# A sort by one-hot products: VectorE's long passes cut into parts, one product written in place

## The chip, the cores and the metric

The kernel runs on one core of one Trainium2 chip (trn2). The metric is the device time of one execution in microseconds (us): 20743.57 us is the median of three runs, which lie between 20735.52 and 20745.73 us. One further execution was taken under the hardware profiler, and all rows below are from it.

The engines are called TensorE (PE in the rows, and PEld for its weight loads), VectorE (DVE), ScalarE (ACT), GpSimd (POOL) and SyncE (SP).

## The reference

The program is one forward pass of a graph network with 6250 nodes of 128 features and 206250 edges: four layers with a norm and a residual sum around each, in turn an attention layer over the edges in both directions, a layer that sums the features of neighbours, an attention layer over the edges in one direction, and an attention layer with features on the edges. Cut to its frame:

```
edge_index = stack([src, dst])
h = relu(layernorm(x));  x = x + gat_both_ways(h, edge_index, ...)
h = relu(layernorm(x));  x = x + complement_of_neighbour_sum(h, src, dst, ...)
h = relu(layernorm(x));  x = x + gat(h, edge_index, ...)
h = relu(layernorm(x));  x = x + attention_with_edges(h, edge_attr_128, edge_attr_128_n2, edge_index, ...)
```

All of them need sums, maxima and softmaxes over the edges that share a node. The kernel therefore first sorts the edges by the block of 128 nodes that their node belongs to: once by target and once by source. Only these two sorts are touched here.

## The kernel before

`program` calls `bucket_edges` twice: with the tag `t_` (edges by target, F = 3 numbers for each edge) and with the tag `s_` (edges by source, F = 5). Each call is a phase of its own; everything else in the program comes after them or between them and does not overlap them.

In `bucket_edges` the 206250 edges lie as 128 partitions by TC = 1612 columns, and are worked in NS = 26 steps of W = 62 columns. There are BK = 50 blocks of nodes. A first loop counts how many edges each partition has for each block in each step, and tables made from these counts say to which place each edge goes: `steps`, `local` and `moves`. The second loop, `place(i, h)` (L427 to L471), runs the 26 steps as 13 passes of two halves, h = 0 and 1. This is what a step does on VectorE, in order:

- `hot` (L431, made by the helper at L347): a one-hot of 50 blocks by 62 columns in bf16, 3100 elements in a partition. L432 sets the first column of each block in `delta` from `steps`.
- L433 and L437 build `above`, 16 by 50 elements, which says how far the step's groups of places move.
- L436, a scan: `state` is the running sum of `hot` and `delta` over all 3100 elements, so that an edge's own entry holds its place.
- L440, the product of `state` and `hot`, written to `ranked` with the two axes exchanged: the input goes by block and then by column, the output by column and then by block, so that successive writes lie 50 f32 apart.
- L441 sums `above` into `lift`. L443 sums `ranked` over the blocks, which then lie side by side, into `pos_f`, one place for each of 62 columns.
- L445 makes `to_f`, the rows of DRAM to which the step's results go. Ahead of it VectorE waits for `s_placed`: ScalarE must have taken the `to_f` of the step before.
- L447 to L452 split the place into row and column numbers. L456 makes `col_hot` (31 by 64 by 2 in bf16) and L459 `row_hot` (31 by 128 by 2), and L465 makes `load`, FV products of `col_hot` with the numbers to be carried (FV = 3 in the target sort, 4 in the source sort).

TensorE then runs 62 matmuls (L270), which put each edge's numbers in its place. ScalarE copies `to_f` to `to` (L288) and the matmuls' result to `send` (L290), and GpSimd issues 16 indirect DMAs a step (L247, PQ = 16) that scatter `send` to the rows in `to`. `to` and `send` have two buffers, one for each half h, and ahead of L288 ScalarE waits until the DMAs that last used that half have landed (`s_scat`). So a step's addresses can't be taken before the scatter of two steps earlier is done, and VectorE stands at L445 until they are.

Nothing is scheduled by a planner: each engine runs its instructions in the order in which the code writes them, with the waits written out. `st.wait()` waits until all counted instructions of VectorE before it are done; instructions with no such line between them follow each other with no wait.

## Time and profile before

| | us |
|---|---|
| median of three runs | 20743.57 |
| the profiled execution | 20737.12 |
| its span in the profile | 20735.4 |
| VectorE busy in the span | 14251.3 (69%) |
| GpSimd busy in the span | 12646.1 (61%) |
| TensorE busy in the span | 13309.1 (64%) |

The shares are means over stages that have little to do with each other. The two sorts lie at the start of the span, before 2800 us, and for them the timeline and the groups of that stretch are what to read. A row of the timeline gives the start in us from the span's start, the duration in us, the engine, the line, the operation and its tiles, and in brackets how long the engine was idle before and what ended that. GpSimd's time in DMA_INDIRECT is the time in which it makes the descriptors of a scatter, not that of the transfer.

### The profile page before, as it was taken

Reading aid. Unit: us, or ns where it says so; the run is one execution under the profiler, and the core shown is the slowest. Engines: PE = TensorE matmul, PEld = TensorE weight load, DVE = VectorE, ACT = ScalarE, POOL = GpSimd, SP = SyncE. Lnnn points to the kernel's source line nnn. Section 1 sums busy time; section 2 is a strip of 40 time slices with the busy share of each in tenths; the row PEclk is TensorE's granted clock in tenths of the full one; section 3 lists DMA queues with packets and bytes.
Section 4 is the critical chain, followed back from the end, with each engine's and each line's share of the span. In section 5 each row is a group of like instructions: output and inputs, shape, how many; then the busy total and the mean of one; then the engine's idle time right before and its main releaser. Section 6 shows DMA issues by size and latency. Waiting matters only on the chain. (4 is left out here: it accounts for less than half of the span.)

```text
span 20735.4 us, 370774 instructions
## 1 busy us (share of the span) xinstructions
PE 13309.1 (64%) x97628; PEld 12654.6 (61%) x97628; DVE 14251.3 (69%) x43839; ACT 6833.5 (33%) x18828; POOL 12646.1 (61%) x11989
## 2 busy tenths in 40 slices
PE   0102237777767777634444677776788888888887
PEld 0101127777757777633333577775788888888887
DVE  8869848888758888711111588886677777777775
ACT  0000115555535555400000355554233333333332
POOL 3855846666646666477775466664555555555553
PEclk8555669989878999855555799997888888888887
DMA  0000022212332112421113222123211111111114
GB/s 6 1 19 1 2 44 49 48 48 48 46 44 48 48 48 48 43 53 51 51 51 34 46 48 48 48 48 30 45 40 41 41 40 40 41 41 40 41 40 33
DMA packets 498614, 822.79 MB, mean 40 GB/s; under 512 B 281806, under 2 KB 316964, under 8 KB 497188
## 3 DMA queue, kind: packets, MB, share of 16 engines
q0 software_dynamic: 382976, 756.79, 17.8%
q1 hardware_dynamic: 114724, 58.22, 2.1%
q14 instruction: 879, 7.20, 0.1%
q8 instruction: 35, 0.57, 0.0%
HBM read 782.78 MB, written 31.46 MB: 39 GB/s over the span
## 5 line engine op out<-in xcount | busy, mean ns | idle before, releaser
L1686 DVE CUSTOM_DVE_ANT_0 e_junk<-e_spread_ps,e_far 128x512 bf16<-128x512 f32 x3712 | 2520.1, 689 | 1173.2 <-PE e_spread_ps L1608 1041.3
L1484 POOL DMA_INDIRECT e_krow<-in_edge_attr,e_idx x1856 | 1804.7, 972 | 2103.7 <-PE e_row_ps L1573 1346.9
L615 POOL DMA_INDIRECT e_rows<-table,e_idx x1856 | 1843.7, 993 | 1229.3 <-issue 552.8
L1608 PE MATMUL e_spread_ps<-ident,e_score 128*128 128x128 f32 x14848 | 2506.7, 303 | 42.6 <-DVE e_gmax L1686 41.9
L615 POOL DMA_INDIRECT e0f_rows<-table,e0f_idx x1856 | 1811.7, 976 | 1173.8 <-issue 557.3
L615 POOL DMA_INDIRECT e0b_rows<-table,e0b_idx x1856 | 1841.9, 992 | 1108.7 <-issue 550.1
L1161 POOL DMA_INDIRECT e_rows<-h_rows,e_idx x1856 | 1812.2, 976 | 753.6 <-issue 487.4
L1484 POOL DMA_INDIRECT e_vrow<-in_edge_attr_n,e_idx x1856 | 1752.6, 944 | 565.6 <-issue 504.7
L1608 PEld LDWEIGHTS e_spread_ps<-ident,e_score 128*128 128x128 f32 x14848 | 2020.5, 158 | 73.0 <-DVE e_gmax L1686 72.2
L1186 PE MATMUL e_sum_ps<-e_rows,e_hot 128*128 128x128 f32 x3712 | 958.2, 440 | 1512.0 <-DMA e_rows<-h_rows,e_idx 1501.1
L1186 PEld LDWEIGHTS e_sum_ps<-e_rows,e_hot 128*128 128x128 f32 x3712 | 826.5, 328 | 1643.6 <-issue 1523.6
L734 DVE CUSTOM_DVE_ANT_0 e0f_junk<-e0f_es_ps,e0f_far 128x512 bf16<-128x512 f32 x1856 | 1204.5, 685 | 144.1 <-ACT e0f_far L645 96.2
L734 DVE CUSTOM_DVE_ANT_0 e0b_junk<-e0b_es_ps,e0b_far 128x512 bf16<-128x512 f32 x1856 | 1205.4, 686 | 117.5 <-ACT e0b_far L645 93.9
L734 DVE CUSTOM_DVE_ANT_0 e_junk<-e_es_ps,e_far 128x512 bf16<-128x512 f32 x1856 | 1205.1, 686 | 116.8 <-ACT e_far L645 92.9
L1211 DVE TENSOR_TENSOR gat_acc<-gat_acc,e_sum_ps 128x128 f32 x464 | 133.3, 287 | 1657.5 <-PE e_sum_ps L1186 1657.5
L247 POOL DMA_INDIRECT source_quads<-s_send,s_to x416 | 895.5, 2153 | 475.3 <-ACT s_send L290 344.6
L247 POOL DMA_INDIRECT target_quads<-t_send,t_to x416 | 878.3, 2111 | 462.0 <-ACT t_send L290 331.3
L1616 PE MATMUL e_misc_ps<-e_new,e_hot_t 128*128 128x8 f32 x3712 | 508.0, 263 | 906.1 <-DVE e_new L1702 906.1
L1616 PEld LDWEIGHTS e_misc_ps<-e_new,e_hot_t 128*128 128x128 f32 x3712 | 465.6, 197 | 994.5 <-DVE e_new L1702 994.5
L705 PE MATMUL e_sum_ps<-e_rows,e_hot 128*128 128x132 f32 x3712 | 600.9, 310 | 675.2 <-DVE e_rows L773 674.9
L705 PE MATMUL e0b_sum_ps<-e0b_rows,e0b_hot 128*128 128x132 f32 x3712 | 605.7, 312 | 659.2 <-DVE e0b_rows L773 658.9
L705 PE MATMUL e0f_sum_ps<-e0f_rows,e0f_hot 128*128 128x132 f32 x3712 | 622.0, 318 | 621.3 <-DVE e0f_rows L773 620.7
(488 smaller groups left out, 36636.6 us busy)
## 6 DMA issues: line engine op xcount, KB each, us to landing
e0f_rows<-table,e0f_idx POOLq DMA_INDIRECT x1856
e0b_rows<-table,e0b_idx POOLq DMA_INDIRECT x1856
e_rows<-h_rows,e_idx POOLq DMA_INDIRECT x1856
e_rows<-table,e_idx POOLq DMA_INDIRECT x1856
e_krow<-in_edge_attr,e_idx POOLq DMA_INDIRECT x1856
e_vrow<-in_edge_attr_n,e_idx POOLq DMA_INDIRECT x1856
target_quads<-t_send,t_to POOLq DMA_INDIRECT x416
source_quads<-s_send,s_to POOLq DMA_INDIRECT x416
```

What stands on the lines that cost most here:

```text
L247: nc.gpsimd.indirect_dma_start(quads[:, :], bass.IndirectOffsetOnAxis(ap=to[:, h, t:t + 1], axis=0), send[:, h, t, :], None).then_inc(s_sc ...
L615: nc.gpsimd.indirect_dma_start(rows[:, r, j, :], None, table[:, :], bass.IndirectOffsetOnAxis(ap=idx[:, r, j:j + 1], axis=0)).then_inc(s_r ...
L705: mm = pe.matmul(sum_ps[:, :], hot[:, r % U, j, :], rows[:, r, j, 0:ROW], start=(j == 0), stop=(j == G - 1))
L734: nc.vector.tensor_tensor_reduce(junk[:, h, :], es_ps[:, h, :], far[:, r % U, :], 1.0, -2 * FAR, ALU.add, ALU.max, gmax[:, h:h + 1]).then_ ...
L1161: nc.gpsimd.indirect_dma_start(rows[:, r, j, :], None, table[:, :], bass.IndirectOffsetOnAxis(ap=idx[:, r, j:j + 1], axis=0)).then_inc(s_r ...
L1186: mm = pe.matmul(sum_ps[:, r, 0:D], hot[:, r, j, :], rows[:, r, j, :], start=(j == 0), stop=(j == G - 1))
L1211: nc.vector.tensor_tensor(acc_b, acc_b, sum_ps[:, r, 0:D], ALU.add).then_inc(s_add, 1)
L1484: nc.gpsimd.indirect_dma_start(ring[:, r % 2, j, :], None, t[:, :], bass.IndirectOffsetOnAxis(ap=idx[:, r, j:j + 1], axis=0)).then_inc(s[r ...
L1608: mm = pe.transpose(spread_ps[:, h % 2, j * P:(j + 1) * P], score[:, r % 2, j, h:h + 1].to_broadcast([P, P]), const["ident"][:, :])
L1616: mm = pe.matmul(new_ps[:, j, :], hot_t[:, r % 2, j * P:(j + 1) * P], new[:, r % 2, :], start=True, stop=True)
L1686: nc.vector.tensor_tensor_reduce(junk[:, h % 2, :], spread_ps[:, h % 2, :], far[:, r % 2, :], 1.0, -2 * FAR, ALU.add, ALU.max, gmax[:, h:h ...
```

## The change

The scan (L436) and the product (L440) are done in five parts of ten blocks, 620 elements each. `col_hot` and each product into `load` are done in two parts, of 16 and 15 of the 31 pairs of columns, and `row_hot` in four, of 8, 8, 8 and 7. As each part of the scan now starts from zero, the tables are built so that at every tenth block `steps` holds the place itself and not the difference to the block before. `ranked` is gone: the product overwrites `state`, with both axes in the same order, and the sum over blocks (L443 before) reads `state` with its axes exchanged, so that successive reads lie 62 f32 apart. Waits between the operations are as before. The first argument of `st.enter` is only the count of instructions in a pass.

```diff
--- before.py
+++ after.py
@@ -163,6 +163,9 @@
     F = 5 if numbered else 3
     RW = QS * F
     FV = F - 1 if numbered else F
+
+    CB, CC = 10, 16
+    parts_b, parts_c, parts_r = -(-BK // CB), -(-(W // 2) // CC), -(-(W // 2) // (CC // 2))
     with Phase(nc) as ctx:
         sb, pb, sem = memory(nc, ctx, tag)
         key_i = sb("key_i", [P, TC], I32)
@@ -176,7 +179,6 @@
         count = sb("count", [P, NS, BK], BF16)
         state = sb("state", [P, BK * W])
         delta = sb("delta", [P, BK * W])
-        ranked = sb("ranked", [P, W, BK])
         steps = sb("steps", [P, NS, BK])
         local = sb("local", [P, NS, BK])
         moves = sb("moves", [P, NS, BK])
@@ -407,10 +409,12 @@
                     st.did(nc.vector.scalar_tensor_tensor(flat(t2)[:, lo:hi], flat(local[:, :, :])[:, lo:hi], float(QS),
                                                           sums[:, 1, k, 0:hi - lo], ALU.mult, ALU.add))
                 st.wait()
-                st.did(nc.vector.tensor_scalar(steps[:, :, 0], t2[:, :, 0], -1.0, None, ALU.add))
                 st.did(nc.vector.tensor_tensor(steps[:, :, 1:BK], t2[:, :, 1:BK], t2[:, :, 0:NB], ALU.subtract))
                 st.wait()
                 st.did(nc.vector.tensor_tensor(steps[:, :, 1:BK], steps[:, :, 1:BK], count[:, :, 0:NB], ALU.subtract))
+                st.wait()
+                for b in range(0, BK, CB):
+                    st.did(nc.vector.tensor_scalar(steps[:, :, b], t2[:, :, b], -1.0, None, ALU.add))
                 st.did(nc.vector.memset(delta[:, :], 0.0))
                 st.did(nc.vector.memset(gb_f[:, 1, :], 0.0))
                 for b in range(NB - 1):
@@ -433,14 +437,19 @@
                     st.did(nc.vector.tensor_tensor(above[:, :, :], units[:, :].unsqueeze(2).to_broadcast([P, PQ, BK]),
                                                    of(local).unsqueeze(1).to_broadcast([P, PQ, BK]), ALU.is_ge))
                     st.wait()
-                    st.did(nc.vector.tensor_tensor_scan(state[:, :], flat(hot[:, :, :]), delta[:, :], 0.0, ALU.add, ALU.add))
+                    for b in range(0, BK, CB):
+                        part = slice(b * W, min(BK, b + CB) * W)
+                        st.did(nc.vector.tensor_tensor_scan(state[:, part], flat(hot[:, :, :])[:, part], delta[:, part], 0.0,
+                                                            ALU.add, ALU.add))
                     st.did(nc.vector.tensor_tensor(above[:, :, :], above[:, :, :],
                                                    of(moves).unsqueeze(1).to_broadcast([P, PQ, BK]), ALU.mult))
                     st.wait()
-                    st.did(nc.vector.tensor_tensor(ranked[:, :, :].rearrange("p w b -> p b w"), state_v, hot[:, :, :], ALU.mult))
+                    for b in range(0, BK, CB):
+                        part = slice(b, min(BK, b + CB))
+                        st.did(nc.vector.tensor_tensor(state_v[:, part, :], state_v[:, part, :], hot[:, part, :], ALU.mult))
                     st.did(nc.vector.tensor_reduce(lift[:, :], above[:, :, :], AX.X, ALU.add))
                     st.wait()
-                    st.did(nc.vector.tensor_reduce(pos_f[:, :], ranked[:, :, :], AX.X, ALU.add))
+                    st.did(nc.vector.tensor_reduce(pos_f[:, :], state_v.rearrange("p b w -> p w b"), AX.X, ALU.add))
                     dve.wait_ge(s_placed, i * 2 + (h + 1))
                     nc.vector.tensor_tensor(to_f[:, :], lift[:, :], units[:, :], ALU.add).then_inc(s_to, 1)
                     st.wait()
@@ -452,26 +461,37 @@
                     st.did(nc.vector.tensor_copy(pq[:, :, :], pq_i[:, :, :]))
                     st.wait()
                     dve.wait_ge(s_moved, i * 2 + (h + 1))
-                    wide = [P, W // 2, P, 2]
-                    nc.vector.tensor_tensor(col_hot[:, :, :, :], lanes_2[:, 0:64, :].unsqueeze(1).to_broadcast([P, W // 2, 64, 2]),
-                                            pq[:, 1, :].rearrange("p (c k) -> p c k", k=2).unsqueeze(2).to_broadcast([P, W // 2, 64, 2]),
-                                            ALU.is_equal).then_inc(s_col, 1)
-                    st.did(nc.vector.tensor_tensor(row_hot[:, :, :, :], lanes_2[:, :, :].unsqueeze(1).to_broadcast(wide),
-                                                   pq[:, 0, :].rearrange("p (c k) -> p c k", k=2).unsqueeze(2).to_broadcast(wide),
-                                                   ALU.is_equal))
+                    def hots(part, side, lanes):
+                        v = pq[:, side, :].rearrange("p (c k) -> p c k", k=2)[:, part, :]
+                        wide = [P, part.stop - part.start, lanes, 2]
+                        return (lanes_2[:, 0:lanes, :].unsqueeze(1).to_broadcast(wide), v.unsqueeze(2).to_broadcast(wide), ALU.is_equal)
+
+                    for c in range(0, W // 2, CC):
+                        part = slice(c, min(W // 2, c + CC))
+                        mm = nc.vector.tensor_tensor(col_hot[:, part, :, :], *hots(part, 1, 64))
+                        if part.stop == W // 2:
+                            mm.then_inc(s_col, 1)
+                        else:
+                            st.did(mm)
+                    for c in range(0, W // 2, CC // 2):
+                        part = slice(c, min(W // 2, c + CC // 2))
+                        st.did(nc.vector.tensor_tensor(row_hot[:, part, :, :], *hots(part, 0, P)))
                     dve.wait_ge(s_col, i * 2 + (h + 1))
                     for f in range(FV):
                         v = piece[:, f, bass.ds(i * (2 * W) + h * W, W)].rearrange("p (c k) -> p c k", k=2)
-                        mm = nc.vector.tensor_tensor(load[:, :, f, :, :], col_hot[:, :, :, :],
-                                                     v.unsqueeze(2).to_broadcast([P, W // 2, 64, 2]), ALU.mult)
-                        if f == FV - 1:
-                            mm.then_inc(s_payload, 1)
-                        else:
-                            st.did(mm)
+                        for c in range(0, W // 2, CC):
+                            part = slice(c, min(W // 2, c + CC))
+                            mm = nc.vector.tensor_tensor(load[:, part, f, :, :], col_hot[:, part, :, :],
+                                                         v[:, part, :].unsqueeze(2).to_broadcast([P, part.stop - part.start, 64, 2]),
+                                                         ALU.mult)
+                            if f == FV - 1 and part.stop == W // 2:
+                                mm.then_inc(s_payload, 1)
+                            else:
+                                st.did(mm)
                     st.wait()
 
                 with dve.Fori(0, HALF) as i:
-                    st.enter(i, 2 * (13 + FV - 1))
+                    st.enter(i, 2 * (13 - 3 + 2 * parts_b + parts_r + (parts_c - 1) + FV * parts_c - 1))
                     for h in range(2):
                         place(i, h)
                     st.leave(HALF)
```

Only VectorE's stream changes. On it, in one step of the target sort, the scan, the product and the sum stood like this before (`t_` is the tag of the target sort; L55 is the instruction that prepares a wait):

```order
L436 SCALAR_TENSOR_TENSOR t_state<-t_hot,t_delta 128x3100
L437 REGISTER_ALU
L437 TENSOR_TENSOR t_above<-t_above,t_moves 128x800
L55 REGISTER_ALU
L440 TENSOR_TENSOR t_ranked<-t_state,t_hot 128x50x62
L441 TENSOR_REDUCE t_lift<-t_above 128x16
L55 REGISTER_ALU
L443 TENSOR_REDUCE t_pos_f<-t_ranked 128x62
```

and now, at the same place of VectorE's stream:

```order
L442 SCALAR_TENSOR_TENSOR t_state<-t_hot,t_delta 128x620 x5
L444 REGISTER_ALU
L444 TENSOR_TENSOR t_above<-t_above,t_moves 128x800
L55 REGISTER_ALU
L449 TENSOR_TENSOR t_state<-t_state,t_hot 128x620 x5
L450 TENSOR_REDUCE t_lift<-t_above 128x16
L55 REGISTER_ALU
L452 TENSOR_REDUCE t_pos_f<-t_state 128x62
```

Nothing has changed places: two instructions have become five each, and the product's and the sum's operand is `state`.

At the end of the same step VectorE made the one-hots and the load before in five instructions (ISA and REGISTER_ALU rows set addresses):

```order
L456 TENSOR_TENSOR t_col_hot<-t_lanes,t_pq 128x3968
L459 TENSOR_TENSOR t_row_hot<-t_lanes,t_pq 128x7936
L465 REGISTER_ALU
L465 TENSOR_TENSOR t_load<-t_col_hot,t_piece 128x31x128
L465 ISA
```

and now in twelve, of which the load's first two stand here for six:

```order
L471 TENSOR_TENSOR t_col_hot<-t_lanes,t_pq 128x2048
L471 TENSOR_TENSOR t_col_hot<-t_lanes,t_pq 128x1920
L478 TENSOR_TENSOR t_row_hot<-t_lanes,t_pq 128x2048 x3
L478 TENSOR_TENSOR t_row_hot<-t_lanes,t_pq 128x1792
L484 REGISTER_ALU
L484 TENSOR_TENSOR t_load<-t_col_hot,t_piece 128x16x128
L484 ISA
L484 TENSOR_TENSOR t_load<-t_col_hot,t_piece 128x15x128
L484 ISA
```

The order is kept; no wait stands between the parts of one operation.

## Rows read from the trace of the kernel before

**Rows 1.** Groups of instructions by line, both sorts: busy us, mean ns | idle before, releaser

```profile
L247 POOL DMA_INDIRECT target_quads<-t_send,t_to x416 | 878.3, 2111 | 462.0 <-ACT t_send L290 331.3 <-issue 130.3 <-ACT t_to L288 0.3
...
L445 DVE TENSOR_TENSOR t_to_f<-t_lift,t_units 128x16 f32<-128x16 f32 x26 | 4.5, 173 | 108.8 <-ACT t_to L288 108.8
...
L445 DVE TENSOR_TENSOR s_to_f<-s_lift,s_units 128x16 f32<-128x16 f32 x26 | 4.5, 172 | 78.9 <-ACT s_to L288 78.9
```

**Rows 2.** Timeline of one late step, target sort: start us, us, engine, line, operation [idle before]

```profile
773.82 1.77 DVE L347 TENSOR_TENSOR t_hot<-t_lanes_w,t_key_block 128x3100 bf16<-128x3100 bf16 x1
...
799.80 0.17 DVE L445 TENSOR_TENSOR t_to_f<-t_lift,t_units 128x16 f32<-128x16 f32 x1 [5.49 <-ACT t_to L288]
...
813.47 1.76 DVE L347 TENSOR_TENSOR t_hot<-t_lanes_w,t_key_block 128x3100 bf16<-128x3100 bf16 x1
```

**Rows 3.** Timeline of the first three steps, target sort, VectorE and GpSimd

```profile
321.94 6.49 DVE L465 TENSOR_TENSOR t_load<-t_col_hot,t_piece 128x3968 bf16<-128x3968 bf16 x3
...
328.35 1.77 DVE L347 TENSOR_TENSOR t_hot<-t_lanes_w,t_key_block 128x3100 bf16<-128x3100 bf16 x1
...
336.67 2.06 POOL L247 DMA_INDIRECT target_quads<-t_send,t_to  x1 [331.33 <-ACT t_send L290]
...
351.97 4.29 DVE L459 TENSOR_TENSOR t_row_hot<-t_lanes,t_pq 128x7936 bf16<-128x7936 bf16 x1
...
356.17 6.49 DVE L465 TENSOR_TENSOR t_load<-t_col_hot,t_piece 128x3968 bf16<-128x3968 bf16 x3
...
357.39 1.83 POOL L247 DMA_INDIRECT target_quads<-t_send,t_to  x1 [0.31 <-issue]
...
362.58 1.76 DVE L347 TENSOR_TENSOR t_hot<-t_lanes_w,t_key_block 128x3100 bf16<-128x3100 bf16 x1
...
365.37 6.62 DVE L436 TENSOR_TENSOR_SCAN t_state<-t_hot,t_delta 128x3100 f32<-128x3100 bf16 x1
...
365.48 7.28 POOL L247 DMA_INDIRECT target_quads<-t_send,t_to  x1 [0.30 <-issue]
...
373.06 6.50 POOL L247 DMA_INDIRECT target_quads<-t_send,t_to  x1 [0.30 <-issue]
...
379.87 0.95 POOL L247 DMA_INDIRECT target_quads<-t_send,t_to  x1 [0.30 <-issue]
...
396.72 1.77 DVE L347 TENSOR_TENSOR t_hot<-t_lanes_w,t_key_block 128x3100 bf16<-128x3100 bf16 x1
...
397.94 1.38 POOL L247 DMA_INDIRECT target_quads<-t_send,t_to  x1 [0.30 <-issue]
```

**Rows 4.** VectorE's groups by line and shape, target sort: busy us, mean ns

```profile
L436 DVE TENSOR_TENSOR_SCAN t_state<-t_hot,t_delta 128x3100 f32<-128x3100 bf16 x26 | 172.0, 6616 | 0.9
...
L379 DVE TENSOR_TENSOR_SCAN t_state<-t_moves,t_state 128x1300 f32<-128x1300 f32 x1 | 2.9, 2865 | 0.0
...
L440 DVE TENSOR_TENSOR t_ranked<-t_state,t_hot 128x3100 f32<-128x3100 f32 x26 | 154.8, 5954 | 0.9
...
L413 DVE TENSOR_TENSOR t_steps<-t_steps,t_count 128x1274 f32<-128x1274 f32 x1 | 1.5, 1485 | 0.0
...
L393 DVE TENSOR_TENSOR t_groups<-t_last,t_groups 128x50 f32<-128x50 f32 x1 | 0.2, 210 | 0.0
...
L399 DVE TENSOR_TENSOR t_state<-t_delta,t_local 128x1300 f32<-128x1300 f32 x1 | 2.6, 2600 | 0.0
...
L443 DVE TENSOR_REDUCE t_pos_f<-t_ranked 128x62 f32<-128x3100 f32 x26 | 87.9, 3382 | 0.9
```

**Rows 5.** Timeline: first and last instruction of the target sort's loop

```profile
294.25 1.77 DVE L347 TENSOR_TENSOR t_hot<-t_lanes_w,t_key_block 128x3100 bf16<-128x3100 bf16 x1 [0.24 <-DVE target_groups L421]
...
1344.64 0.96 POOL L247 DMA_INDIRECT target_quads<-t_send,t_to  x1 [0.30 <-issue]
```

**Rows 6.** Timeline: first and last instruction of the source sort's loop

```profile
1675.07 1.77 DVE L347 TENSOR_TENSOR s_hot<-s_lanes_w,s_key_block 128x3100 bf16<-128x3100 bf16 x1 [0.24 <-DVE source_groups L421]
...
2749.57 0.96 POOL L247 DMA_INDIRECT source_quads<-s_send,s_to  x1 [0.30 <-issue]
```

## The prediction

> **What bounds the kernel now.** The page's shares are means over stages, so I went to the stretch that the change touches, the two sorts, and read the groups by line there first. The costliest is GpSimd's: in the target sort its 416 indirect DMAs take 2111 ns each, and VectorE stands 108.8 us at L445 in that sort and 78.9 us in the other, each time for ScalarE's copy of the addresses [rows 1], which itself waits for the scatter of two steps earlier. So late in a sort GpSimd's descriptors set the pace. The timeline of a late step shows it: from one `hot` to the next 813.47 - 773.82 = 39.65 us, of which 5.49 us is VectorE's wait at L445 [rows 2]. Early in the sort, before GpSimd has a backlog, a step is 396.72 - 362.58 = 34.14 us, and VectorE has no gap in it [rows 3].
>
> Why GpSimd is slow is in the same early step [rows 3]. A DMA that falls in the sums (L441, L443) takes 0.95 us (the row at 379.87), and the next starts 0.30 us later: 1.26 us each. One that starts 0.11 us into the scan takes 7.28 us and ends at 372.76, 0.77 us after the scan (365.37 + 6.62 = 371.99). One in the product takes 6.50 us. One that starts in the first of the three load products takes 1.83 us: its end, 359.22, is 0.91 us behind the start of the second (356.17 + 6.41/3 = 358.31). So a DMA that meets an operation of VectorE with two operands in SBUF gets through where that operation hands over to the next, some 0.9 us behind that start; one can pass at each such boundary, if the boundaries are 0.9 + 0.3 = 1.2 us apart. Between the DMAs at 365.48 and 397.94 there are ten others: 12 in a step of 34.14 us, where 16 are needed. The last four run free, while VectorE waits: 4 x 1.26 = 5.0 us, and 34.14 + 5.0 = 39.2, near the 39.65 seen.
>
> **The change, part by part.** First VectorE's own time in a step, as spacing from one start to the next.
>
> What one more instruction costs: `row_hot`, 7936 elements, takes 356.17 - 351.97 = 4.20 us to the next start and a load product, 3968, takes 6.41/3 = 2.137 us [rows 3], so 0.520 ns for an element and 0.07 us for the instruction. The two scans agree: (6616 - 2865)/1800 = 2.084 ns for an element, 3100 of them 6.46 us [rows 4], which leaves 0.16 us of busy time, about half of which lies under the next start. I take 0.07 us. Parts added: scan 4, product 4, `col_hot` 1, `row_hot` 3, load 3 (4 in the source sort): 15 (16), so +1.05 us (+1.1 us). The upper bound is 0.16 us for each, if nothing overlapped: +2.4 us.
>
> The product loses its exchanged output. L413 and L393, products or differences in f32 that run along memory (L413 is in place with a bf16 second operand, as the new one is), give (1485 - 210)/1224 = 1.04 ns for an element; 3100 are 3.2 us, against 5.95 us busy for L440 [rows 4]. That is -2.55 us, beside the parts' starts counted above.
>
> The sum now reads with a step of 62 f32. No sum in the trace does that. The lower bound is the sum as it is, 3.38 us. The nearest row for a read with a step is L399, whose first input steps by 26 f32: 1300 elements in 2.60 us, 2.0 ns each; and L440, whose output steps by 50 f32, needs 1.9 [rows 4]. From both, (5954 - 2600)/1800 = 1.86 ns for an element, whether the step is in the read or the write. By that the sum over 3100 elements takes as long as L440 did, 5.95 us: +2.57 us. I take this one. The bound above is twice that addition, +5.1 us, since no row shows more than one such step in an operation's path; it would put 134 us on the sum below.
>
> Together: 34.14 + 1.05 - 2.55 + 2.57 = 35.2 us for a step of the target sort; the source sort has one more load product (2.14 us) and one more part: 37.4 us. By its own work VectorE becomes some 1 us slower in a step. The gain must come from the wait at L445.
>
> GpSimd's side, by the boundary rule. Scan parts are 620 x 2.084 + 0.07 = 1.36 us apart, over 1.2, so each boundary passes one DMA: 5 where there was 1. Product parts are 620 x 1.04 + 0.07 = 0.72 us apart, so every second passes one: 2 to 3 where there was 1. The sums and the small operations behind them leave 5.95 + about 1.9 us without a long two-operand pass: 6 where there were 4. Parts of `col_hot`, `row_hot` and the load are 2048 x 0.520 + 0.07 = 1.13 us apart, just under 1.2: every second passes one, 1 + 2 + 3 where there were 1 + 1 + 3. With `hot`'s own that is 20 or 21 in a step of 35.2 us. Needed are 16. Even if the 1.13 us parts passed one less, GpSimd keeps up, so the wait at L445 goes, and what is late next is nothing on GpSimd's side: VectorE's own passes set the step. TensorE's matmuls and ScalarE's copies lie beside the next step's passes as before.
>
> The sort's end: behind VectorE's last load come the matmuls, the copy and the last 16 DMAs. From the first payload to the first DMA it was 336.67 - 328.35 = 8.3 us [rows 3], and 16 free DMAs are 20.2 us: 28.5 us (some 4 us more, an estimate, in the source sort with its wider matmuls).
>
> Target sort: 294.25 + 26 x 35.2 + 28.5 = 1238 us, against the last DMA's end at 1344.64 + 0.96 = 1345.6 [rows 5]: -108 us. Source sort: 1675.07 + 26 x 37.4 + 32.5 = 2680, against 2749.57 + 0.96 = 2750.5 [rows 6]: -70 us. Four more small writes of `steps` and one more wait, once in a sort, cost under 1 us. All that follows is shifted and not changed. Sum: -178 us on the profiled execution's 20737.1, or 20559. The median of the timed runs is 6.5 us above that execution: 20565 us.
>
> A rule of the Trainium skill speaks against this. SBUF — State Buffer, section "Who interferes with whom": an operation of VectorE with two SBUF inputs and a GpSimd operation that reads SBUF exclude each other, and whichever was issued first holds the shared port for its whole instruction. By it a DMA that gets in at a boundary would keep VectorE's next part waiting. The trace agrees with the first half: the DMAs are held for the whole of a pass. For the second half it shows nothing so far: the three load products take 6.41 us from start to start with no DMA about (321.94 to 328.35) and 6.41 us with one passing at each boundary (356.17 to 362.58) [rows 3].
>
> **The rivals.**
>
> The sum's stepped read costs nothing. For it: it reads one operand only, and no sum here was measured that way. Against: L399's read and L440's write cost the same. GpSimd still has 16 (some 19 in a step). Then -2.57 x 52 = -134 us more: 20431 us.
>
> The parts do not help GpSimd as counted, because nothing passes between parts that follow without a wait. Against: it does between the load products, which have no wait between them. Then 12 DMAs and 2 more in the longer sum, and two run free in VectorE's wait: 35.2 + 2.5 = 37.7 us, about 1.9 us under 39.65 in each of 52 steps: -100 us, some 20645. Near it lies the case in which the starts of the parts cost 0.16 us each: 15.5 x 0.09 x 52 = 73 us back, 20638.
>
> GpSimd holds VectorE, as the rule above has it: at each boundary where a DMA gets in, the next part starts only when the DMA is through. The place is the ten or so boundaries a step outside the sums, the price up to 0.85 us each: 35.2 + 8.5 = 43.7 us, 4 us over 39.65, and 52 x 4 = +210 us: 20950. It makes the kernel slower from 4.4/10 = 0.44 us a boundary. Against it stand the 6.41 us with and without DMAs.
>
> No change at all would need the waits at L445 to come back for another reason, with 4.4 us in a step; I see none.
>
> **How the numbers follow.** The forecast, 20565, has 0.62, with 20525 to 20610 as its own range; the cheap sum, 20431, 0.15; less help or dearer parts, 20638 to 20645, 0.12; no change 0.03; GpSimd holding VectorE 0.08. The range of 8 in 10 takes in the first three: 20425 to 20700, and its upper end also the sum's bound above (20565 + 134). A measurement of this kernel can tell about 0.2%, 41 us, from no change; faster by more than that are the first three, 0.89; within it 0.03; slower 0.08.
>
> **What would show it.** In the changed profile the wait of L454 (L445 before) for ScalarE should be all but gone, and GpSimd's 416 DMAs should take 1.1 to 1.5 us in the mean, since some still meet a part. Steps should be 35.2 and 37.4 us all through the loop. The scan parts should be 1.45 us busy and 1.36 apart, the product parts 0.8 and 0.72, the sum at L452 5.95 us. If L452 is at 3.4, the first rival is right; if the wait at L454 stays with DMAs as long as a whole scan, the second; if the parts are farther apart where a DMA passes than where none does, the third. The forecast is wrong if any of these terms is off by more than 1 us in a step.

## The result, and the profile after

The changed kernel takes 20361.99 us (median; 20359.46 to 20365.14) where the kernel before takes 20739.54 on the same chip: a ratio of 0.9818, 95% interval 0.9801 to 0.9835. It is 378 us faster, and 178 had been forecast; the time lies below the range. Profiled execution against profiled execution, 20359.46 - 20737.12 = -377.7 us.

Where the time went, by places in the program that both traces have: the target sort's last DMA ends 1345.6 - 1236.5 = 109 us earlier [rows 5], the source sort's 2750.5 - 2570.6 = 180 us earlier [rows 6], so 71 us more. The other 198 us come behind the sorts, where not one line was changed. The last DMAs of the two sorts:

```profile
1235.53 0.96 POOL L249 DMA_INDIRECT target_quads<-t_send,t_to  x1 [0.31 <-issue]
...
2569.67 0.96 POOL L249 DMA_INDIRECT source_quads<-s_send,s_to  x1 [0.30 <-issue]
```

**The sorts.** Groups by line, five of the target sort and one of the source sort (busy us, mean ns | idle before, releaser):

```profile
L249 POOL DMA_INDIRECT target_quads<-t_send,t_to x416 | 552.9, 1329 | 678.3 <-ACT t_send L292 555.3 <-issue 115.6 <-ACT t_to L290 7.3
...
L442 DVE TENSOR_TENSOR_SCAN t_state<-t_hot,t_delta 128x620 f32<-128x620 bf16 x130 | 177.1, 1429 | 0.9
L452 DVE TENSOR_REDUCE t_pos_f<-t_state 128x62 f32<-128x3100 f32 x26 | 154.5, 5944 | 0.9
L449 DVE TENSOR_TENSOR t_state<-t_state,t_hot 128x620 f32<-128x620 f32 x130 | 95.2, 798 | 0.9
...
L454 DVE TENSOR_TENSOR t_to_f<-t_lift,t_units 128x16 f32<-128x16 f32 x26 | 4.3, 165 | 0.0
...
L454 DVE TENSOR_TENSOR s_to_f<-s_lift,s_units 128x16 f32<-128x16 f32 x26 | 4.3, 165 | 0.0
```

GpSimd's DMA fell from 2111 to 1329 ns, and the 108.8 and 78.9 us that VectorE stood ahead of the addresses are 0.0 in both sorts [rows 1]. The in-place product is down to 5 x 0.798 us and the stepped sum up to 5.944 [rows 4]. One late step, VectorE and GpSimd (start us, us, engine, line, operation [idle before]):

```profile
786.18 1.76 DVE L349 TENSOR_TENSOR t_hot<-t_lanes_w,t_key_block 128x3100 bf16<-128x3100 bf16 x1
...
788.98 6.81 DVE L442 TENSOR_TENSOR_SCAN t_state<-t_hot,t_delta 128x620 f32<-128x620 bf16 x5
...
795.53 1.02 POOL L249 DMA_INDIRECT target_quads<-t_send,t_to  x1 [9.51 <-ACT t_send L292]
...
814.75 6.69 DVE L484 TENSOR_TENSOR t_load<-t_col_hot,t_piece 128x2048 bf16<-128x2048 bf16 x6
814.96 1.83 POOL L249 DMA_INDIRECT target_quads<-t_send,t_to  x1 [0.30 <-issue]
817.10 1.90 POOL L249 DMA_INDIRECT target_quads<-t_send,t_to  x1 [0.30 <-issue]
...
821.36 1.76 DVE L349 TENSOR_TENSOR t_hot<-t_lanes_w,t_key_block 128x3100 bf16<-128x3100 bf16 x1
```

From `hot` to `hot` it is 821.36 - 786.18 = 35.18 us instead of 39.65 [rows 2], and now GpSimd stands, 9.51 us in this step, for the payload: VectorE's own passes set the step.

**Behind the sorts.** Five edge stages follow. The windows run from the first row gather to the last in each (us of the stage, busy us with instructions of PE, PEld, DVE, ACT, POOL, then PE's granted clock, the DMA share, GB/s); the third, 2400.5 and 2395.6 us, is left out. First the kernel before:

```profile
3009.00:5735.00 2726.00, 2101.97 (x16492) 2066.08 (x16492) 2248.59 (x9155) 1548.44 (x4594) 1810.72 (x1855) 0.90 0.25 48
5965.00:8686.00 2721.00, 2061.68 (x16495) 2024.69 (x16496) 2248.04 (x9155) 1552.36 (x4589) 1841.22 (x1856) 0.91 0.25 48
...
11609.00:14325.00 2716.00, 2040.42 (x16497) 2002.16 (x16498) 2250.28 (x9157) 1556.99 (x4589) 1843.01 (x1856) 0.91 0.25 48
14578.00:20546.00 5968.00, 5019.08 (x38731) 4901.90 (x38732) 4298.25 (x13357) 1823.82 (x4152) 3552.56 (x3707) 0.90 0.17 41
```

The changed kernel:

```profile
2830.00:5534.00 2704.00, 2084.78 (x16493) 2047.29 (x16493) 2248.95 (x9155) 1553.52 (x4589) 1822.99 (x1855) 0.90 0.25 49
5762.00:8270.00 2508.00, 2024.15 (x16498) 1985.69 (x16499) 2250.83 (x9159) 1557.34 (x4589) 1848.07 (x1855) 0.94 0.26 51
...
11195.00:13980.00 2785.00, 2048.55 (x16495) 2011.34 (x16496) 2254.16 (x9155) 1555.06 (x4590) 1841.84 (x1856) 0.90 0.24 47
14233.00:20168.00 5935.00, 5003.42 (x38727) 4886.34 (x38728) 4326.30 (x13356) 1822.13 (x4152) 3550.90 (x3707) 0.90 0.18 41
```

The same instructions, on VectorE the same busy time within 0.7%, and yet the second stage is 213 us shorter, the first 22, the fifth 33, the third 5, and the fourth 69 us longer. Why stands in VectorE's waits and on the queue that brings instructions, here in the second stage (`e0b_`). The wait in the kernel before (engine, what waits <- for what: us in total, times, longest):

```profile
DVE e0b_za L760 <- issue: 251.7, 55, 14.8
```

The instruction queue in the same stretch (packets, MB, share):

```profile
q14 instruction: 283, 2.32, 0.3%
```

The changed kernel's wait, and its queue:

```profile
DVE e0b_za L780 <- PE e0b_look_ps L718: 59.1, 48, 1.3
...
DVE e0b_za L780 <- issue: 9.9, 8, 1.2
```

```profile
q14 instruction: 8, 0.07, 0.0%
```

"issue" is time in which the engine waited for nothing that the profile shows. L760 (L780 after) is the first record of a pass of VectorE's loop over edge groups in `gat_edges`: 8 groups a pass, 368 instructions, 56 passes. In the kernel before it stood there in every pass, about 251.7 / 55 = 4.6 us, and in every pass about 283 / 56 = 5 packets of 2.32 MB / 283 = 8 KB came on the instruction queue. After, 8 packets came in the whole stage, and what is left at that place is 1.2 us a pass, which the profile puts down to TensorE in 48 passes and to nothing in 8. One such stand in the kernel before, beside a group inside the same pass (VectorE, timeline):

```profile
7007.03 0.17 DVE L752 TENSOR_SCALAR gat_shift<-e0b_look 128x4 f32 x1
7007.23 0.17 DVE L760 TENSOR_TENSOR e0b_za<-e0b_look_ps,e0b_rows 128x16 f32<-128x16 f32 x1
...
7012.27 0.17 DVE L752 TENSOR_SCALAR gat_shift<-e0b_look 128x4 f32 x1
7016.73 0.17 DVE L760 TENSOR_TENSOR e0b_za<-e0b_look_ps,e0b_rows 128x16 f32<-128x16 f32 x1 [4.29 <-issue]
```

Inside a pass 0.20 us lie between the two starts; across the branch back it is 4.46. The fourth stage of the changed kernel stands at two places in a pass, with 283 packets as before:

```profile
DVE e_za L780 <- issue: 251.2, 55, 14.4
DVE e_zb L783 <- issue: 79.8, 56, 5.5
```

So the theory to test: the 198 us are not work. The parts of the sorts put 84 more places into VectorE's instruction stream ahead of the edge stages, and where a loop lies in that stream decides whether its branch back waits for instructions (theory P). The rivals: something else of the change reaches the later stages (the sorted data's state in memory, the freed buffer `ranked`, the clock); and within the sorts, that only some of the parts earn their place.

### The profile page after: what moved, and what is told of

Its sections match the earlier page's. It is cut to its first block and busy times, and to the rows that moved or that the text cites. A ratio compares the mean times of both kernels' runs of the same rounds, so it can differ in the third digit from the quotient of the medians.

```text
span 20357.4 us, 371770 instructions
## 1 busy us (share of the span) xinstructions
PE 13251.8 (65%) x97628; PEld 12595.4 (62%) x97628; DVE 14339.8 (70%) x44653; ACT 6840.7 (34%) x18828; POOL 12042.8 (59%) x11989
## 5 line engine op out<-in xcount | busy, mean ns | idle before, releaser
L1206 PEld LDWEIGHTS e_sum_ps<-e_rows,e_hot 128*128 128x128 f32 x3712 | 826.3, 328 | 1638.8 <-issue 1518.7
L249 POOL DMA_INDIRECT source_quads<-s_send,s_to x416 | 606.1, 1457 | 693.9 <-ACT s_send L292 570.3
L725 PEld LDWEIGHTS e_sum_ps<-e_rows,e_hot 128*128 128x128 f32 x3712 | 506.1, 209 | 771.7 <-DVE e_rows L793 771.4
L710 PE MATMUL e0f_es_ps<-ident,e0f_rows 128*128 128x128 f32 x7424 | 978.2, 290 | 0.3 <-DVE e0f_gmax L754 0.3
```

The lines of the kernel that those rows point to most:

```text
L249: nc.gpsimd.indirect_dma_start(quads[:, :], bass.IndirectOffsetOnAxis(ap=to[:, h, t:t + 1], axis=0), send[:, h, t, :], None).then_inc(s_sc ...
L710: mm = pe.transpose(es_ps[:, h, j * P:(j + 1) * P], rows[:, r, j, ROW + h:ROW + h + 1].to_broadcast([P, P]), const["ident"][:, :])
L725: mm = pe.matmul(sum_ps[:, :], hot[:, r % U, j, :], rows[:, r, j, 0:ROW], start=(j == 0), stop=(j == G - 1))
L1206: mm = pe.matmul(sum_ps[:, r, 0:D], hot[:, r, j, :], rows[:, r, j, :], start=(j == 0), stop=(j == G - 1))
```

## The experiments

In all of them "met waits" are waits of VectorE on a semaphore that has long had its value: two of the calls below become one instruction in the built program, which takes a place and does nothing. Places are counted there, from the start of VectorE's program to the loop's first instruction, and given beyond a multiple of 128. Each run is compared with the kernel before on the same chip; on the four chips used, that kernel takes 20741 to 20768 us. Spans of a sort or a stage are from its first DMA's start to its last one's; the fifth stage gathers from two tables, so that its span ends with the second, 5 us behind its window above. Some of the expectations count the three attention stages alone: their backward stage is the second here, and their third the fourth.

**1. The kernel before, moved by 84 places.** Nothing of the change is in it.

```diff
+PAD = {'t_': 84}
...
+                for _ in range(2 * PAD.get(tag, 0)):
+                    dve.wait_ge(s_numbered, 4)
                 dve.wait_ge(s_load, 64)
```

> The kernel before with 84 waits that are already met, put into VectorE's stream of the target sort where it stands some 60 us for the edge list anyway: every later instruction of VectorE then has the place in its stream that it has in the changed kernel, and nothing else is changed. Theory P (the 200 us beyond the sorts come from where VectorE's loop over groups of edges lies in its instruction stream): the backward attention stage falls from 2721 to about 2508 us, with VectorE's 251.7 us of issue idle at L760 there gone, the third edge stage rises by about 69 us, and the sorts stay: total about 20739.5 - 200 = 20540. Rival Q (they come from something else in the change: the freed memory, the earlier end of the sorts, the scatter): the backward stage stays at 2721 and the total at 20740.

Measured: 20573.34 us against 20766.41 (0.9908, 0.9891 to 0.9924), -193 us. The sorts stayed (1006.7 and 1025.8 us, before 1008.0 and 1025.2); the stages became 2705.7, 2518.3, 2401.6, 2792.2 and 5937.7 us, those of the changed kernel within 11 us. VectorE's waits in the second and the fourth stage, with 8 and 283 instruction packets:

```profile
DVE e0b_za L763 <- issue: 11.2, 9, 1.2
...
DVE e_za L763 <- issue: 254.1, 54, 17.9
DVE e_zb L766 <- issue: 79.0, 56, 5.1
```

84 instructions that do nothing give 193 of the 198 us that were not forecast, and the fourth stage's second stand with them. That is theory P.

**2. The changed kernel, its later code a multiple of 128 from where before has it.** The same insertion, 172 met waits.

> The changed kernel with 172 such waits, so that VectorE's later instructions stand 256 places behind where they stand in the kernel before. Theory P with a period of 256 places: the edge stages are as before (2726, 2721, 2401, 2716, 5968 us) and only the sorts differ: total about 20362 + 200 = 20562, which is what the sum over the sorts gave (20565). If the period is another, or Q holds, the backward stage is not back at 2721; under Q the total stays at 20362.

Measured: 20581.94 us (0.9913, 0.9896 to 0.9929), -184 us. The sorts are those of the changed kernel (897.2 and 953.8 us), the stages those of before within 11 us: 2733.4, 2727.6, 2402.3, 2726.7, 5966.5, against 2725.5, 2720.8, 2400.5, 2715.8 and 5973.1. VectorE's wait in the second stage, again with 283 packets:

```profile
DVE e0b_za L783 <- issue: 256.4, 55, 17.6
```

The change without the luck of its place is worth 184 us; 178 had been forecast.

**3. The changed kernel, 128 places on.** 128 met waits: if only the place beyond a multiple of 128 counts, nothing happens.

> The changed kernel with 128 such waits. If what matters repeats every 128 places, all stages are as in the changed kernel: 20362. If it repeats every 256 places or more, the backward stage, which has no issue idle in the changed kernel, gets it back (about +212 us), and others may lose theirs (each about -210): 20150 to 20600. Under Q 20362.

Measured: 20392.00 us (0.9821, 0.9804 to 0.9837); stages 2708.2, 2515.6, 2400.7, 2793.5 and 5941.0. The ratio is the changed kernel's own, 0.9818. This run is the one with which the next three are compared; two of them ran on another chip, on which the kernel before takes 20768.02 us.

**4. Which parts earn their place.** Three kernels with the later code where run 3 has it: the scan and the product in parts (one-hots and load whole), the scan alone, and nothing in parts. In all three the product stays in place.

```diff
-    CB, CC = 10, 16
+    CB, CP, CC, CR = 10, 10, 31, 31      # scan and product
+    CB, CP, CC, CR = 10, 50, 31, 31      # scan alone
+    CB, CP, CC, CR = 50, 50, 31, 31      # nothing in parts
```

> The changed kernel with the scan and the product in five parts each, but the one-hots and the load whole as before, and 44 met waits that keep VectorE's later instructions at their places. Boundary theory: parts of 1.13 us pass one DMA in two, which is what the whole load product of 2.14 us passes, so they help GpSimd only at the row one-hot, and cost 7 (8) starts of 0.07 us: without them a step is 34.7 (36.8) us, GpSimd still gets through 19 or more DMAs a step, the wait for ScalarE stays gone, and the total falls by about 52 x 0.5 = 26 us to 20336. Rival: these parts are needed for GpSimd to keep pace; then VectorE's wait comes back, with 1 us or more in a step, and the total rises by 50 us or more.

> The same with the scan alone in five parts (60 met waits). Boundary theory: 18 DMAs pass in a step, which is enough; a step is VectorE's own 34.4 (36.5) us, 0.7 us less than in the changed kernel: about 40 us less, some 20350. If one needs the product's parts too, VectorE's wait comes back and it lies above 20390.

> The changed kernel with the product in place and the sum over the exchanged axes, but no operation in parts; 84 met waits keep VectorE's later instructions at the places they have in the changed kernel. Boundary theory: the longer sum lets two more DMAs through than before, 14 in a step, so two run in VectorE's wait: late steps of 34.2 + 2.5 = 36.7 us in the target sort, 37.6 in the source sort; the sorts together take about 30 us more than in the changed kernel: some 20420 where the changed kernel has 20390 on this chip. Rival (the parts are all that helps GpSimd, the product in place nothing): late steps of 39.6 and 41 us as before, some 20560.

Measured: scan and product 20368.50 us (0.9809, 0.9792 to 0.9825), scan alone 20360.62 (0.9804, 0.9787 to 0.9820), nothing 20437.10 (0.9842, 0.9826 to 0.9859), against 20392.00 with all parts: 24 and 31 us less, where 26 and 40 had been expected, and 45 more, where 30 had. Sorts, target and source: 886.1 and 940.1; 879.3 and 933.5; 941.5 and 954.8; all parts 898.9 and 954.1. The parts of one-hots, load and product only cost: 11 or 12 starts a step, by the prediction's price 11.5 x 0.07 x 52 = 42 us, and the two sorts are 19.6 + 20.6 = 40 us shorter without them (31 in the whole, since the first edge stage was 9 us longer in that run; run 6 has both kernels on one chip, and there it is 46). With nothing in parts VectorE stands for the addresses again, less than in [rows 1] (groups by line, both sorts):

```profile
L457 DVE TENSOR_TENSOR t_to_f<-t_lift,t_units 128x16 f32<-128x16 f32 x26 | 4.4, 171 | 41.5 <-ACT t_to L291 41.5
...
L457 DVE TENSOR_TENSOR s_to_f<-s_lift,s_units 128x16 f32<-128x16 f32 x26 | 4.3, 166 | 6.8 <-ACT s_to L291 6.8
```

So the product in place with its longer sum, nothing in parts, already takes 67 of the 109 us off the target sort and 70 of 71 off the source sort. The two sorts are 43 us longer than with all parts: late steps of the target sort take 37.2 us instead of the 36.7 expected. In this kernel GpSimd has work left over in every step, so its rate can be counted: before VectorE's wait comes back, 14 DMAs pass in a step of 34.2 us in the target sort, as expected, and 15 in a step of 36.4 us in the source sort, where the kernel before passes 12 and 13. With 15 of the 16 needed, the source sort is nearly over when the wait comes back, in its last four steps.

**5. Two placed kernels that missed.** The kernel before, and scan and product in parts, with met waits ahead of the first and of the second edge stage (`e0b_`), the latter by `dve.wait_ge(s_slot, 16)` in `gat_edges`.

```diff
+PAD = {'t_': 35, 'e0b_': 42}       # the kernel before
+PAD = {'t_': 123, 'e0b_': 42}      # scan and product in parts
...
                 dve.wait_ge(s_slot, 16)
+                for _ in range(2 * PAD.get(tag, 0)):
+                    dve.wait_ge(s_slot, 16)
```

> The kernel before, its sorts unchanged, with 35 met waits in the target sort and 42 at the start of the backward attention stage, so that VectorE's loop of all three attention stages over groups of edges starts at a place whose remainder by 128 is 86 or 88, near the 93 at which the changed kernel's backward stage had no issue idle. Theory P: all three stages fall to about 2510 us, from 2726, 2721 and 2716: -640 us, 20766 - 640 = 20130, a larger gain than the whole change. If the window round 93 does not reach down to 86, stages stay at 2720; if P is wrong, 20766.

> Scan and product in five parts, one-hots and load whole (20368 in the run before this), with 123 and 42 met waits that put the same three loops at remainders 86, 86 and 88. Theory P: the first stage falls from 2707 and the third from 2792 to about 2515 us: 20368 - 190 - 275 = 19900. If the window does not reach 86, the backward stage rises to 2720 and the total lies near 20570.

Measured: 20679.37 us (0.9958, 0.9942 to 0.9975) and 20474.51 (0.9860, 0.9843 to 0.9876). The first stage lost its stand in both (2515.7 and 2512.4 us, 8 packets), the second and the fourth did not: 2815.8 and 2794.8 us in the kernel before, 2813.0 and 2800.1 in the other. VectorE's waits in those two stages, kernel before:

```profile
DVE e0b_za L765 <- issue: 363.5, 55, 21.6
...
DVE e_za L765 <- issue: 196.1, 42, 16.5
DVE e_junk L739 <- issue: 67.7, 56, 4.9
```

The place 86 is free of stands in the first stage and not in the second: the limits lie a little farther on from stage to stage. What shifts them against the count, the runs do not show. But the second stand in a pass tells where a limit is, if a stand means that the loop has run into one. In the second stage both stands lie ahead of one record, 363.5 / 55 = 6.6 us a pass instead of 4.6, at 4 places behind the loop's start at 86, so the limit is at 90; in the fourth the second stand is 9 behind 95 and 16 behind 88, both 104. By these, a loop that starts a few places behind its limit should be free of stands. All places seen so far: first stage 51 and 7 stand, 86 free; second 9 and 86 stand, 93 free; fourth 11, 95 and 88 stand.

**6. All three loops placed behind their limits**, at 86, 96 and 111: the kernel before, the changed kernel, and the scan alone in parts.

```diff
+PAD = {'t_': 35, 'e0b_': 52, 'e2_': 13}      # the kernel before
+PAD = {'t_': 79, 'e0b_': 52, 'e2_': 13}      # the changed kernel
+PAD = {'t_': 11, 'e0b_': 52, 'e2_': 13}      # the scan alone
```

> The kernel before, with waits that are already met put ahead of three loops of VectorE: 35 in the target sort, 52 in the second edge stage, 13 in the fourth, so that the three loops of 368 instructions start (counted in the program) at 86, 96 and 111 beyond a multiple of 128. Theory (a loop of 368 is free of stalls only where it starts within some 16 places behind a multiple of 128 of the places that the fetch sees, and between two stages these shift by some 14 against the count): all three stages lose their stall and their 275 instruction packets each: 2505 to 2520 us each instead of 2726, 2721 and 2716, so 20767 - 3 x 208 = 20140 us (20100 to 20190). Rival (the window is another, as the two runs before that missed would allow): one or two of the stages stay at 2700 to 2815 us with 283 packets, 20350 to 20700 us.

> The changed kernel, its three loops of 368 instructions put at the same places, 86, 96 and 111 beyond a multiple of 128 (79, 52 and 13 met waits). Theory: the same three stages as in the placed kernel before, 2505 to 2520 us each, so that between the two only the sorts differ: 184 us (what the changed kernel gained where the later stages lay as before's), some 19960 us (19920 to 20010). Rival (something else of the change reaches the later stages): the difference between the two placed kernels is not 175 to 195 us, or the stages of the two differ by more than 10 us.

> The changed kernel with only the scan in parts (product, one-hots and load whole, product in place), and the three loops of 368 instructions at 86, 96 and 111 beyond a multiple of 128. Theory: the stages as in the two placed kernels, the sorts some 30 us under the changed kernel's: 19930 us (19880 to 19980), the fastest of all, about 4% under the kernel before.

Measured, against 20745.72 us: the kernel before 20081.99 (0.9682, 0.9666 to 0.9698), the changed kernel 19909.17 (0.9597, 0.9581 to 0.9613), the scan alone 19863.31 (0.9574, 0.9558 to 0.9590). The three stages in the changed kernel, placed:

```profile
2830.00:5342.00 2512.00, 2018.47 (x16497) 1979.12 (x16498) 2250.27 (x9157) 1566.07 (x4598) 1854.52 (x1856) 0.94 0.28 51
5575.00:8087.00 2512.00, 2021.19 (x16493) 1982.31 (x16494) 2250.17 (x9155) 1560.75 (x4597) 1852.54 (x1855) 0.94 0.28 51
11012.00:13521.00 2509.00, 2019.13 (x16469) 1980.30 (x16469) 2247.85 (x9149) 1558.93 (x4592) 1846.31 (x1854) 0.94 0.28 51
```

All nine stages of the three kernels take 2507 to 2512 us, with 8 packets each, and the whole program has 55 or 56 packets on that queue, where the changed kernel has 604:

```profile
q14 instruction: 56, 0.46, 0.0%
```

Between the two placed kernels lie 172.8 us, a little under the 175 to 195 expected: the sorts differ by 109.0 and 72.7, and the five later stages are together 7 us longer in the changed one, no single one by more than 5. Of the rival's two signs the first, a difference outside 175 to 195 us, is there by 2 us; the second, a stage that differs by more than 10, is not. All three times lie 11 to 18 us under the ranges expected: those had been counted from 20767 us, and on this chip the kernel before takes 20745.72. The placed kernel before gains 664 us where 627 had been expected: by the spans 636 in the three loops, and 35 in the fifth stage, which the expectation had left out. The last of the three beats both kernels of this case: 4.3% under the kernel before.

**7. What is the product in place worth once the scan is in parts?** As the last kernel, the product again with its exchanged output.

```diff
+        ranked = sb("ranked", [P, W, BK])
...
-  ...tensor_tensor(state_v[:, part, :], state_v[:, part, :], hot[:, part, :], ALU.mult)
+  ...tensor_tensor(ranked[:, :, part].rearrange("p w b -> p b w"), state_v[:, part, :], hot[:, part, :], ALU.mult)
-  ...tensor_reduce(pos_f[:, :], state_v.rearrange("p b w -> p w b"), AX.X, ALU.add)
+  ...tensor_reduce(pos_f[:, :], ranked[:, :, :], AX.X, ALU.add)
```

> The scan alone in parts: as the last kernel (scan in five parts, one-hots and load whole, the three loops at 86, 96 and 111), but the product again writes its exchanged output into a second buffer and the sum reads that along memory. By the prediction's terms VectorE's step is the same (the product 2.55 us dearer, the sum 2.57 us cheaper), and GpSimd passes 2 DMAs less in a step, since the sum has 2.5 us less in which they run free: 15.9 instead of 17.9, where 16 are needed. Theory: GpSimd just keeps up, the sorts are 4 to 10 us longer together than with the product in place, and the whole is 0 to 15 us over that kernel: in effect the product in place is worth nothing once the scan is in parts. Rival (the product in place is itself a gain, since the long product with its exchanged output holds GpSimd's DMAs 6.5 us): the sorts are 30 us or more longer, with VectorE waiting for ScalarE ahead of the addresses again.

Measured: 19863.83 us against 20740.96 (0.9575, 0.9559 to 0.9591), the same ratio as with the product in place (0.9574); the sorts 876.5 and 930.6 us, 4 us shorter together where 4 to 10 longer were expected. VectorE's own step is 0.09 us shorter here, 34.34 instead of 34.43. Once the scan is in parts, the product in place is worth nothing. GpSimd just keeps up, as expected: 16 DMAs a step, and in most steps of the target sort no pause between them. The buffer `ranked` is back in this kernel, and the three stages still take 2506 to 2513 us. No wait for addresses came back, though a DMA that starts in the product is still held, here 6.50 us (timeline, VectorE and GpSimd):

```profile
785.15 5.96 DVE L453 TENSOR_TENSOR t_ranked<-t_state,t_hot 128x3100 f32<-128x3100 f32 x1
785.31 6.50 POOL L251 DMA_INDIRECT target_quads<-t_send,t_to  x1 [0.30 <-issue]
...
811.77 6.81 DVE L446 TENSOR_TENSOR_SCAN t_state<-t_hot,t_delta 128x620 f32<-128x620 bf16 x5
811.88 2.11 POOL L251 DMA_INDIRECT target_quads<-t_send,t_to  x1 [0.30 <-issue]
814.29 1.04 POOL L251 DMA_INDIRECT target_quads<-t_send,t_to  x1 [0.31 <-issue]
815.63 1.04 POOL L251 DMA_INDIRECT target_quads<-t_send,t_to  x1 [0.30 <-issue]
```

Here DMAs pass at the scan's boundaries, one at each, and the five parts take 6.81 us; in the changed kernel's step above no DMA was about until the last part (GpSimd stood until 795.53), and they take 6.81 as well.

## Why the prediction was right, and where it was wrong

**VectorE's step: right.** 35.2 and 37.4 us were forecast. Measured are 35.18, and in the source sort 2052.59 - 2015.23 = 37.36:

```profile
2015.23 1.77 DVE L349 TENSOR_TENSOR s_hot<-s_lanes_w,s_key_block 128x3100 bf16<-128x3100 bf16 x1
2052.59 1.77 DVE L349 TENSOR_TENSOR s_hot<-s_lanes_w,s_key_block 128x3100 bf16<-128x3100 bf16 x1
```

Its terms hold one by one: scan parts 1.429 us busy (1.45 forecast), product parts 0.798 (0.8), the stepped sum 5.944 (5.95), so that the cheap sum is out. The forecast's -2.55 for the product does not follow from the two figures beside it, 3.2 and 5.95, which are 2.75 apart: it allows some 0.2 us for the instruction itself. Measured in run 4 with nothing in parts, the product in place takes 3.386 us, 2.57 less than before, so 2.55 was right. The sum eats this with 2.56 us, and run 7 shows the same in the whole kernel.

**GpSimd: right in what it decides.** The wait at the addresses is 0.0 in both sorts, DMAs take 1329 and 1457 ns. How many DMAs a step of the changed kernel could pass, 20 or 21 by the forecast, cannot be read, as GpSimd stands for payloads. But the same way of counting gave 14 for nothing in parts and 15.9 for run 7, and 14 and 16 were measured (target sort); and the two rates behind it are there: parts of the load, 1.13 us apart, pass one at every second boundary (starts at 814.96 and 817.10), and in run 7 scan parts pass one at each (814.29 and 815.63). The rule of the Trainium skill that was weighed (SBUF — State Buffer, "Who interferes with whom") holds here in one direction: GpSimd's DMAs wait for the end of VectorE's pass, 6.50 us in run 7, while VectorE's next part does not wait for a DMA that got in, 6.81 us with and without.

**The sorts: right.** -108 and -70 us forecast, -109 and -71 measured. With the later code kept where it was, or free of stands on both sides, the change is worth 184 and 173 us for the 178 forecast.

**"All that follows is shifted and not changed": wrong**, and this step alone put the time outside the range. What follows is shifted in time, and also in VectorE's instruction stream, by 84 places, and the edge stages answer to that: -22, -213, -5, +69 and -33 us, some -200 together. That the sum is a gain is luck: the fourth stage alone went the other way. The prediction put this term at nothing and set no bound on it, though the trace of the kernel before already showed the stands: there, "issue" is the largest item in VectorE's waits of three stages, 229 to 252 us each, with 283 instruction packets beside it.

A rule of the Trainium skill fits the mechanism: Runtime: NRT & Kernel Launch, "Instruction fetch mechanics", says that instructions are prefetched in sequence only, and that a taken branch whose target is not in the buffer must wait for a fetch. The runs agree in kind: the stand is at the branch back, and it comes and goes with packets on the instruction queue. In size they differ from that page's blocks of 16 KiB (256 instructions) on this queue, q14, and the measurement decides: here a packet is 8 KB, half of that, and 128 places on gives the same stages. (The other instruction queue in the traces, q8, has 35 packets of 0.57 MB, 16 KB each, in the kernel before, the changed kernel and the placed ones.)

An estimate from these numbers is that a loop of 368 = 2 x 128 + 112 touches three chunks of 128 if it starts within 16 places behind a limit, and otherwise four. With the limits read in run 5, 90 and 104, and one assumed 14 ahead of these for the first stage, 76, that agrees with every place of the runs, and the two places chosen by it for run 6, 96 and 111, were free. The times at which the packets start in the traces bear it out. In the second stage of the kernel before, a packet starts inside each of the 55 stands, 2.62 us (median) before VectorE goes on, and another 0.18 us before; the other three of a pass start 9.40, 24.63 and 39.80 us after it has gone on, so 15.2 us apart. At the pace of a pass without stands, 43.5 us for 368 instructions in the placed kernel before, 128 instructions take 15.1 us. The third packet also tells, as an estimate, where the first limit in a pass lies: 9.40 / 43.5 x 368 = 80 places behind the start at 9, so at 89; in the first stage 3.18 us behind 51, so at 78; in the fourth 11.19 us behind 11, so at 106. In the stages without stands no packet comes from one branch back to the next, but for one in a single pass of the first stage.

**Open.** Why the limits lie some 14 places farther on from stage to stage; why the first stage, with all its packets, is 22 us shorter where it starts at 7 (a pass takes 46.90 us in the median instead of 47.40 at 51); and the fifth stage, whose loop has 277 instructions. Its span was 5973 and 5966 us where it starts at 49 (the kernel before, run 2) and 5938 to 5941 at every other place tried, with 6 instruction packets in either case. That goes with the place, but no wait in the records says how.

## What to carry to other kernels

A change that adds or removes instructions moves every loop behind it on that engine; before costing the rest at nothing, look at each later loop for "issue" at the first instruction behind its branch back and for packets on the instruction queue, and give such a term both signs. Where they are there, instructions that do nothing can be worth more than the change itself: here a hundred of them (35, 52 and 13) 664 us, against 173 to 184. To free an engine that gets through only between another's long passes, cut the longest pass and stop when the waiting engine just keeps up: five parts of the scan did all of it, and every further start was a cost.

## What the runs showed of the hardware that I had not expected

Instruction fetch is not free in a loop: where 5 packets of 8 KB come in a pass of 368 instructions, VectorE stands about 4.6 us at the branch back, and 1.2 us in the placed kernels, where none come. Over 56 passes that made a stage of the kernel before 209 to 214 us longer than in its placed form (run 6), and a shift of 10 places, from 86 to 96, took the second stage from 2815.8 to 2507.1 us. Where VectorE loses its stands, TensorE's granted clock over the stage (a mean of its two levels, 1.2 and 2.4 GHz) goes from 0.90 or 0.91 to 0.94, and its busy time from 2102 to 2018 us in the first stage; how the two hang together no run here shows. And a sum that reads with a step of 62 f32 takes 5.944 us for 3100 elements where reading along memory takes 3.38 [rows 4].
